# Experts that begin on four images instead of five, closer normings, and places of slots worked out on GpSimd

## Chip, cores and metric

One Trainium2 chip, one of its cores. The metric is device time in microseconds of one execution of the whole program. Beside the measured times there is one profiled execution, whose instructions and transfers are timed one by one; "the trace" means its records. TensorE is written PE, VectorE DVE, ScalarE ACT, GpSimd POOL and SyncE SP.

## What is computed

Eight images of 32 x 32 pixels with 128 channels, so 8192 tokens of 128 values, go through three layers, each added to its input. The part that the change touches is the last one:

```python
x = x + conv(group_norm(x))                     # stage 1
t = tokens(x)
t = t + attention_and_mlp(layer_norm(t))        # stage 2; its MLP: gelu(h2 @ W1.T + b1) @ W2.T + b2
# stage 3, on flat = layer_norm(t), 8192 x 128:
probs = softmax(flat @ router_w.T)              # 8 experts
topk_probs, topk_idx = top_k(probs, 2)          # each token goes to 2 experts
h = silu(flat @ w1[e].T) * (flat @ w3[e].T)     # 341 wide, expert e
t = t + sum over the two experts of gate * (h @ w2[e].T)
```

## The kernel before

The program is a row of blocks; at the end of each, all engines meet. The convolution, the attention, the MLP stage (up to about 622 us) and the expert stage follow each other. All is float32, part of it split into a high and a low half so that three fast products make one exact one. `tok` holds all tokens on the chip.

**MLP stage.** 16 chunks of 512 tokens, two to an image. A loop over n = -3 .. 18 is written out for every engine, so that each engine's order is fixed by hand. In step n, PE multiplies chunk n+1 by the first weights (`up`, L1400 to L1402), turns the normed rows of chunk n+2 (`turn_h`, L1408) and multiplies chunk n by the second weights (`down`, L1417). DVE adds the result of `down` to `tok` (`residual`) and folds the statistics of each finished image (`fold`); ACT then normalises the image into `hx` (`rows`, L1512), PE turns it and makes the router's logits, DVE takes the best two experts (`top`) and works out where in the DRAM buffer `xs` each token's row goes (`spot`, which writes `didx`). Image b is routed in step 2b+3 and placed in step 2b+4. After step 17, `table` works out which rows each slot of the expert stage takes.

GpSimd does two things in this stage. It norms the rows that `turn_h` needs (`norm(m, j)`, L1564, four tiles to a chunk), chunks 0 to 7 ahead of everything else, chunks 8 to 15 later. And it sends each image's rows to `xs` with indirect DMAs (`dispatch(b, j, k)`, L1244): an image has 8 tiles, each tile goes once to its tokens' first expert and once to the second, so 16 dispatches an image. `FIRST` images are sent in this stage, each after its image is placed; a norming follows each pair of dispatches, so that the 32 normings lie among 32 pairs.

**Expert stage.** Rows of `xs` are taken in 136 slots of 128 rows, each of one expert (`SLOTS`, 2 x 64 tiles and 8 for rests). The table puts slots first that need only the first `FIRST` images. `SURE` = 16 FIRST - 7 slots need only those; ahead of the load of slot `SURE` SP waits until everything has been sent. The engines again have a fixed order. For slot n:

- SP loads 128 rows into `xg[n % 8]` (L1826), after PE has turned slot n-8 (`x_turned`) and the places of slot n-8 have been picked (`place_picked`);
- PE turns it (L1892), in the iteration in which it finishes slot n-3; ACT and DVE split it (`xh`, `xl`), PE makes the two hidden products (L1903 to L1905), ACT applies silu, DVE multiplies (L1995), PE turns (L1911), DVE copies (L2000, L2001), PE makes y (L1920), ACT copies it to `yt` (L1971);
- DVE picks the places: `sidx`, one whole number for each of the 128 rows, 2 x token + which of its two experts this is (L2042);
- GpSimd scatters `yt` by `sidx` to the DRAM buffer `mixed` (`scatter`, L1850). In the first iterations it also sends the images that are left: `LEAD` dispatches ahead of the loop, then one ahead of each scatter. `y_free` lets ACT run ahead of the scatters by some ten slots.

The chunks are then put together: SP loads both results of 512 tokens (`load(c)`, 512 KB, L1805), DVE adds the first times its gate to `tok` (`add_first`, L2028), ACT scales the second (L1954), GpSimd adds it (`add`, L1860), and the chunk is stored. `EARLY` = 2 FIRST chunks belong to images whose slots are surely done; they are handled within the last 4 EARLY iterations, from slot `ADD_AT` on, each loaded at iteration `LOAD_AT` + 4c of SP's loop (which is about eight slots ahead of the others). The other 16 - EARLY chunks come after the last scatter, in a tail.

Of the kernel before, what the change touches and what calls it, by code (L numbers as in the profile page):

```python
# [13 lines left out]
P = 128  # L14
# [31 lines left out]

FIRST = 5
SEGS = 3 * EXPERTS + 1  # L50
C_SEG = C_SPARE + EXPERTS
C_SEGC = C_SEG + 9 * SEGS
# [65 lines left out]
def conv_attn_moe(nc, x, w_red, b_red, w_tap, b_tap, n1g, n1b, wq, wkv, wproj, bproj,  # L118
# [4 lines left out]
    with ExitStack() as ctx:  # L123
        def sb(name, shape, dt=F32, scope=ctx):
            return scope.enter_context(nc.sbuf_tensor(name, shape, dt))
# [1109 lines left out]
        dispatched = [sem(f"dispatched{r}") for r in range(NX)]  # L1235
        filled = sem("filled")

        tail = sb("tail", [P, EXPERTS], mybir.dt.int32)
        ex = res[:, 40:44, :].rearrange("p k c -> p (k c)").rearrange("p (t e) -> p t e", e=EXPERTS)
        spare = res[:, 44:53, :].rearrange("p k c -> p (k c)")[:, 0:EXPERTS * ROW].rearrange("p (e c) -> p e c", c=ROW)  # L1240
# [10 lines left out]
        with ExitStack() as ph:  # L1251
# [83 lines left out]
            with nc.Block() as block:  # L1335
# [7 lines left out]
                def _(pe):  # L1343
# [76 lines left out]
                    def step(n):  # L1420
                        has = has_of(n)
                        route = route_of[n] if n in route_of else None
                        mine = W_STEPS[n] if n in W_STEPS else []
                        for g in mine[:1]:
                            turn_weights(g)
                        if has(1):
                            up(n + 1, 0)
                        if route is not None:
                            turn_x(2 * route)
                        if has(1):  # L1430
                            up(n + 1, 1)
                        if has(2):
                            turn_h(n + 2)
                        for g in mine[1:2]:
                            turn_weights(g)
                        if route is not None:
                            turn_x(2 * route + 1)
                        if has(1):
                            up(n + 1, 2)
                        if route is not None:  # L1440
                            logits(2 * route)
                        if has(1):
                            up(n + 1, 3)
                        for g in mine[2:]:
                            turn_weights(g)
                        if route is not None:
                            logits(2 * route + 1)
                        if n in rank_of:
                            ranks(rank_of[n])
                        if has(0):  # L1450
                            down(n)

                    def table():
# [97 lines left out]
                @block.gpsimd  # L1551
                def _(pool):
                    def weights_low(g):
                        _, dst, low = groups[g]
                        w(pool, "w_out", g + 1)
                        pool.tensor_tensor(low, WHOLES[g % len(WHOLES)], dst.bitcast(F32), ALU.subtract).then_inc(S["w_low"], 1)

                    AHEAD = 8

                    def norm(m, j):  # L1560
                        if j == 0:
                            w(pool, "ht_turned", m - 1)
                        t = m * CT + j
                        ins = pool.tensor_scalar(ht[m % 2][:, j, :], res[:, t, :], sc_c2[:, t:t + 1], sc_d2[:, t:t + 1], ALU.mult, ALU.add)  # L1564
                        if j == CT - 1:
                            ins.then_inc(S["ht_ready"], 1)

                    for m in range(AHEAD):
                        for j in range(CT):
                            norm(m, j)  # L1570
                        for g in W_STEPS[m - 3] if m - 3 < 3 else []:
                            if g < 2 * EXPERTS:
                                weights_low(g)
                    for b in range(FIRST):
                        w(pool, "hx_ready", 2 * b + 2)
                        w(pool, "names", b + 1)
                        w(pool, "placed_", b + 1)
                        for j in range(BT):
                            for k in range(2):
                                dispatch(pool, b, j, k)  # L1580
                            m = AHEAD + 2 * b + j // CT
                            if m < CHUNKS:
                                norm(m, j % CT)

                @block.vector
                def _(dve):
# [98 lines left out]

                    def step(n):
                        has = has_of(n)
                        if has(-1):
                            residual(n - 1)
                        if n in fold_of:  # L1690
                            fold(fold_of[n])
                        if has(2):
                            low(n + 2)
                        if n in rank_of:
                            spot(rank_of[n])
                        if n in route_of:
                            top(route_of[n])

# [52 lines left out]
        with ExitStack() as ph:  # L1751
# [28 lines left out]
            FULL = FIRST * BT * 2 + EXPERTS  # L1780
            EARLY = FIRST * BT // CT
            ADD_AT = SLOTS - EARLY * CT
            LOAD_AT = ADD_AT + 7
            remaining = [(b, j, k) for b in range(FIRST, BATCH) for j in range(BT) for k in range(2)]

            def w(eng, name, n):

# [3 lines left out]
            with nc.Block() as block:  # L1791
# [53 lines left out]
                @block.gpsimd  # L1845
                def _(pool):
                    def scatter(n):
                        w(pool, "place_picked", n)
                        w(pool, "y_ready", n)
                        pool.indirect_dma_start(mixed, bass.IndirectOffsetOnAxis(sidx[n % RY][:, :], 0), yt[n % RY][:, :], None  # L1850
                                                ).then_inc(scattered[n % RY], 16)
                        if n >= FREE:
                            pool.wait_ge(scattered[(n - FREE) % RY], 16 * ((n - FREE) // RY + 1))
                            pool.sem_inc(S["y_free"], 1)
# [5 lines left out]
                        pool.tensor_tensor(t1, t1, y[c % YR][:, :, 1, :], ALU.add).then_inc(S["both"], 1)  # L1860

                    pool.sem_inc(S["y_free"], RY)
                    LEAD = 4
                    for d in remaining[:LEAD]:
                        dispatch(pool, *d)
                    for n in range(SLOTS):
# [118 lines left out]
                def _(dve):  # L1985
# [46 lines left out]
                    for n in range(-3, SLOTS):  # L2032
                        if n + 3 < SLOTS:
                            split_x(n + 3)
                        if 0 <= n + 2 < SLOTS:
                            gate_h(n + 2)
                        if 0 <= n + 1 < SLOTS:
                            keep_h(n + 1)
                        if n >= 0:
                            w(dve, "y_free", n)  # L2040

                            dve.scalar_tensor_tensor(sidx[n % RY][:, :], xg[n % R][:, P + 1:ROW], expert_f[:, n:n + 1], xg[n % R][:, P:P + 1],  # L2042
                                                     ALU.is_equal, ALU.add).then_inc(S["place_picked"], 1)
                        if n in range(GATES_AT, GATES_AT + 5):
                            gates_part(n - GATES_AT)
                        if n >= ADD_AT:
                            add_first(*divmod(n - ADD_AT, CT))
# [29 lines left out]
```

## Time and profile before

| what | us |
|---|---|
| three runs | 1171.13, 962.80, 965.01 |
| their median | 965.01 |
| the profiled execution, its own time | 959.23 |
| its span in the trace | 957.4 |

The span runs from the first to the last record; 1.83 us of the execution's time lie around it. One of the three runs stands far from the other two and is not used further.

### The profile page before, as it was taken

To read this page: it belongs to the slowest core of one execution; us is meant where nothing else is said; L and a number is where in the kernel's file an instruction comes from. 1 tells how busy PE (TensorE), PEld (TensorE's weight loads), DVE (VectorE), ACT (ScalarE), POOL (GpSimd) and SP (SyncE) were. 2 spreads that over 40 slices of the span, in tenths; PEclk is the share of its full clock that TensorE was granted. 3 is DMA by queue.
4 is the path that set the end of the run, shared out by engine and by line. 5 is a ranking of instruction groups with operands and counts; after the bars stand their busy time and mean duration, and the time that the engine had idled before them with its cause. 6 is when DMAs were issued, how large, how long until landed. Compare 5 with 4: busy or idle time off the path is not lost. (4 is left out here: it accounts for less than half of the span.)

```text
span 957.4 us, 20229 instructions
## 1 busy us (share of the span) xinstructions
PE 778.9 (81%) x5351; PEld 661.7 (69%) x5351; DVE 621.3 (65%) x2116; ACT 426.9 (45%) x1152; POOL 489.6 (51%) x566
## 2 busy tenths in 40 slices
PE   1589988846898888949978979389999999999960
PEld 1233333236888888838867868379999999988860
DVE  3478998766567777533655555547767777777754
ACT  1234323135666666537644443234444444444433
POOL 0111111115677777956188884057777754455453
PEclk9999999978899999959999898579999999999985
DMA  4200100030000000001011111044333222344436
GB/s 115 78 23 23 30 14 0 1 111 7 2 1 1 2 1 2 1 0 39 28 46 46 46 48 37 0 105 102 86 87 87 85 78 65 87 123 129 117 112 218
DMA packets 59895, 52.27 MB, mean 55 GB/s; under 512 B 9532, under 2 KB 53140, under 8 KB 59796
## 3 DMA queue, kind: packets, MB, share of 16 engines
q1 hardware_dynamic: 45920, 31.76, 12.4%
q0 software_dynamic: 8448, 17.45, 5.4%
q10 hardware_dynamic: 5428, 1.85, 0.8%
q8 instruction: 48, 0.79, 0.4%
q14 instruction: 51, 0.42, 0.1%
HBM read 28.34 MB, written 22.69 MB: 53 GB/s over the span
## 5 line engine op out<-in xcount | busy, mean ns | idle before, releaser
L1850 POOL DMA_INDIRECT mixed<-yt,sidx x136 | 130.5, 959 | 104.8 <-ACT yt L1971 70.5
L1244 POOL DMA_INDIRECT xs<-hx,didx x128 | 124.6, 973 | 81.5 <-POOLq L1335 33.6
L1920 PE MATMUL bank<-w2T,hmt 128*128 (+1 forms) x816 | 115.7, 278 | 0.8 <-DVE hmt L2001 0.8
L597 DVE TENSOR_TENSOR res<-bank,norm 128x512 f32<-128x512 f32 x144 | 95.2, 686 | 24.5 <-PE bank L427 22.8
L1920 PEld LDWEIGHTS bank<-w2T,hmt 128*128 128x128 f32 (+1 forms) x816 | 103.6, 194 | 1.2 <-issue 1.0
L1995 DVE TENSOR_TENSOR hm<-bank,sl 128x342 f32<-128x342 f32 x136 | 70.0, 514 | 43.0 <-ACT sl L1945 32.3
L1971 ACT ACTIVATE yt<-bank 128x128 f32<-128x128 f32 x136 | 37.7, 277 | 133.8 <-PE bank L1920 131.7
L496 POOL TENSOR_TENSOR redu<-redu_full,redu 32x512 fp32r<-32x512 f32 x16 | 20.2, 1276 | 150.3 <-ACT redu L470 150.3
L427 PEld LDWEIGHTS bank<-redu,w_taps 128*128 128x128 f32 x144 | 25.0, 191 | 74.4 <-DVE res L597 44.9
L427 PE MATMUL bank<-redu,w_taps 128*128 128x512 f32 x144 | 63.3, 478 | 15.4 <-DVE res L597 14.2
L1945 ACT ACTIVATE sl<-bank 128x342 f32<-128x342 f32 x136 | 62.1, 456 | 19.9 <-PE bank L1905 6.9
L1911 PE MATMUL bank<-cst,hm 128*128 128x128 f32 (+1 forms) x408 | 67.8, 275 | 0.8 <-issue 0.5
L1417 PE MATMUL bank<-downT,mgv 128*128 128x128 f32 x512 | 65.0, 289 | 0.0
L1989 DVE TENSOR_TENSOR xl<-bank,xh 128x128 fp32r<-128x128 f32 x136 | 39.3, 289 | 36.3 <-ACT xh L1940 35.8
L1417 PEld LDWEIGHTS bank<-downT,mgv 128*128 128x128 f32 x512 | 62.7, 203 | 0.1
L1021 POOL TENSOR_SCALAR sm<-sm,linv 128x192 f32<-128x192 f32 x64 | 48.7, 777 | 19.8 <-DVE linv L1148 19.8
L1911 PEld LDWEIGHTS bank<-cst,hm 128*128 128x128 f32 (+1 forms) x408 | 55.3, 147 | 3.5 <-issue 1.2
L2000 DVE COPY hmt<-bank 128x256 f32<-128x256 f32 x136 | 56.5, 415 | 0.1
L1903 PE MATMUL bank<-w1H,xh 128*128 x136 | 56.2, 413 | 0.2
L391 PE MATMUL bank<-res 128*32 128x512 f32 x384 | 52.9, 624 | 0.8 <-DVE res L597 0.8
L1892 PE MATMUL bank<-cst,xg 128*128 128x128 f32 x136 | 38.6, 284 | 14.4 <-DVE xl L1989 7.8
L1497 ACT ACTIVATE mgv<-bank,col 128x512 f32<-128x512 f32 x64 | 43.6, 688 | 14.7 <-PE bank L1402 13.7
(302 smaller groups left out, 2090.2 us busy)
## 6 DMA issues: line engine op xcount, KB each, us to landing
xg<-xs SPq DMA_DIRECT2D x136, 65.0 KB
res<-mixed SPq DMA_DIRECT2D x16, 512.0 KB, 4.9
stage<-in_x SPq DMA_DIRECT2D x8, 512.0 KB, 4.1
out<-tok SPq DMA_DIRECT2D x10, 256.0 KB, 4.8
mixed<-yt,sidx POOLq DMA_INDIRECT x136
xs<-hx,didx POOLq DMA_INDIRECT x128, 2.3
out<-tok ACTq DMA_DIRECT2D x6, 256.0 KB, 3.8
res<-in_L_ffn_w SPq DMA_DIRECT2D x1, 1364.0 KB, 6.4
```

The source lines that it names most:

```text
L391: ins = pe.matmul(convb[h][rows, :], sel[:, t, rows], prod[t], start=(r == 0), stop=(r == NR - 1), skip_group_check=True)
L427: pe.matmul(tapb[g % TB][:, :], w_taps[:, t * P:(t + 1) * P], redu[s][g // TAPS][:, :], start=True, stop=True).then_inc(S["taps"], 1)
L597: dve.tensor_tensor(prod[t].rearrange("p (h w) -> p h w", w=SIDE), tapb[g % TB][:, :].rearrange("p (h w) -> p h w", w=SIDE), norm[s][:, 16 ...
L1244: pool.indirect_dma_start(xs, bass.IndirectOffsetOnAxis(didx[b % NX][:, j, k:k + 1], 0), hx[b % NX][:, j, :], None).then_inc(dispatched[b ...
L1417: ins = pe.matmul(downb[:, c], gv[n % 2][:, k, c], downT[:, k, :], start=(k == 0), stop=(k == UPS - 1))
L1850: pool.indirect_dma_start(mixed, bass.IndirectOffsetOnAxis(sidx[n % RY][:, :], 0), yt[n % RY][:, :], None).then_inc(scattered[n % RY], 16)
L1903: pe.matmul(o, xh[r][:, :], wh[:, a], start=True, stop=False)
L1911: ins = pe.transpose(hb[0:m, k * P:(k + 1) * P], hm[n % 2][:, a:a + m], ident)
L1920: ins = pe.matmul(yb[n % 2][:, 0:P], hmt[n % 2][0:m, k, :], w2T[0:m, c], start=(k == 0), stop=(k == len(HT) - 1))
L1945: act.activation(sl[n % 2][:, :], h1b[n % 2][:, 0:HIDP], ACT.Silu).then_inc(S["silu"], 1)
L1995: dve.tensor_tensor(hm[n % 2][:, :], h3b[n % 2][:, 0:HIDP], sl[n % 2][:, :], ALU.mult).then_inc(S["h_ready"], 1)
L2000: dve.tensor_copy(hmt[n % 2][:, 0:2, :], hb[:, 0:2 * P].rearrange("p (k c) -> p k c", c=P))
```

## The change

`FIRST` goes from 5 to 4. With it `SURE` goes from 73 to 57, `FULL` from 88 to 72, `EARLY` from 10 to 8 and `ADD_AT` from 96 to 104. Four images (64 dispatches) and, under the name `MORE`, the first half of the fifth (8) are sent in the MLP stage, so 72 instead of 80; 56 instead of 48 are left for the expert stage, 6 instead of 4 of them ahead of its loop. The 32 normings lie among the first 26 pairs of dispatches and come ahead of their pair; from pair 26 on, each dispatch waits until the one before it has landed. The `down` of the last chunk goes to the head of its step, its `residual` and `fold` ahead of the routing of image 6. In the expert stage `sidx` is worked out by GpSimd between the dispatch and the scatter, no longer by DVE. `LOAD_AT` goes from `ADD_AT + 7` to `ADD_AT + 2`.

```diff
-FIRST = 5
+FIRST = 4
@@ MLP stage
+        MORE = [(j, k) for j in range(4) for k in range(2)]
@@ tensor, step(n)
+                        if n == CHUNKS - 1:
+                            down(n)
                         for g in mine[:1]:
                             turn_weights(g)
...
-                        if has(0):
+                        if has(0) and n < CHUNKS - 1:
                             down(n)
@@ gpsimd
-                    AHEAD = 8
+                    AHEAD, NORM_PAIRS = 8, 26
...
+                    def normed(pairs):
+                        return min((CHUNKS - AHEAD) * CT, pairs * (CHUNKS - AHEAD) * CT // NORM_PAIRS)
+
+                    def landed(b, j, k):
+
+                        if j + k:
+                            pool.wait_ge(dispatched[b % NX], 16 * (2 * BT * (b // NX) + 2 * j + k))
+
                     for b in range(FIRST):
                         w(pool, "hx_ready", 2 * b + 2)
                         w(pool, "names", b + 1)
                         w(pool, "placed_", b + 1)
                         for j in range(BT):
+                            for t in range(normed(b * BT + j), normed(b * BT + j + 1)):
+                                norm(AHEAD + t // CT, t % CT)
                             for k in range(2):
+                                if b * BT + j >= NORM_PAIRS:
+                                    landed(b, j, k)
                                 dispatch(pool, b, j, k)
-                            m = AHEAD + 2 * b + j // CT
-                            if m < CHUNKS:
-                                norm(m, j % CT)
+                    w(pool, "placed_", FIRST + 1)
+                    w(pool, "hx_ready", 2 * FIRST + 2)
+                    w(pool, "names", FIRST + 1)
+                    for j, k in MORE:
+                        landed(FIRST, j, k)
+                        dispatch(pool, FIRST, j, k)
@@ vector, step(n)
-                        if has(-1):
+                        if has(-1) and n < CHUNKS:
                             residual(n - 1)
-                        if n in fold_of:
+                        if n in fold_of and n < CHUNKS:
                             fold(fold_of[n])
...
+                        if n == CHUNKS - 1:
+
+                            residual(n)
+                            fold(fold_of[n + 1])
@@ expert stage
-            LOAD_AT = ADD_AT + 7
-            remaining = [(b, j, k) for b in range(FIRST, BATCH) for j in range(BT) for k in range(2)]
+            LOAD_AT = ADD_AT + 2
+            remaining = [(b, j, k) for b in range(FIRST, BATCH) for j in range(BT) for k in range(2)][len(MORE):]
@@ gpsimd, scatter(n)
+                        pool.wait_ge(loaded[n % R], 16 * (n // R + 1))
+
+                        pool.tensor_scalar(sidx[n % RY][:, :], xg[n % R][:, P + 1:ROW], expert_f[:, n:n + 1], xg[n % R][:, P:P + 1],
+                                           ALU.is_equal, ALU.add).then_inc(S["place_picked"], 1)
                         w(pool, "place_picked", n)
                         w(pool, "y_ready", n)
...
-                    LEAD = 4
+                    LEAD = 6
@@ vector, the slots' loop
-                        if n >= 0:
-                            w(dve, "y_free", n)
-
-                            dve.scalar_tensor_tensor(sidx[n % RY][:, :], xg[n % R][:, P + 1:ROW], expert_f[:, n:n + 1], xg[n % R][:, P:P + 1],
-                                                     ALU.is_equal, ALU.add).then_inc(S["place_picked"], 1)
```

## Rows read from the trace of the kernel before

**Rows 1.** Windows: bounds, length, busy PE PEld DVE ACT POOL, clock, DMA share, GB/s
```profile
150.00:200.00 50.00, 35.35 (x198) 13.25 (x196) 40.68 (x103) 10.54 (x18) 5.72 (x5) 0.96 0.00 0
475.00:571.00 96.00, 78.42 (x549) 70.02 (x548) 50.56 (x274) 48.11 (x95) 79.02 (x97) 0.93 0.14 46
571.00:623.00 52.00, 34.95 (x239) 32.10 (x238) 28.29 (x182) 17.08 (x37) 14.38 (x16) 0.70 0.07 21
627.00:743.00 116.00, 115.55 (x877) 114.49 (x878) 79.47 (x273) 50.05 (x165) 83.39 (x89) 0.98 0.35 94
827.00:929.00 102.00, 92.12 (x646) 87.50 (x644) 75.62 (x242) 45.12 (x159) 51.49 (x51) 0.95 0.44 124
```

**Rows 2.** Waits view: who waited for whom, us in total, times, longest
```profile
PEld bank L1408 <- POOL mht L1564: 20.6, 7, 4.5
```

**Rows 3.** Timeline of GpSimd, MLP stage: start us, duration, line, operation [idle <- releaser]
```profile
475.48 1.20 POOL L1244 DMA_INDIRECT xs<-hx,didx  x1 [13.96 <-DVE didx L1669]
...
477.98 0.46 POOL L1564 TENSOR_SCALAR mht<-res,sc_c,sc_d 128x128 f32<-128x128 f32 x1
...
569.40 0.45 POOL L1564 TENSOR_SCALAR mht<-res,sc_c,sc_d 128x128 f32<-128x128 f32 x1
...
588.99 0.96 POOL L1244 DMA_INDIRECT xs<-hx,didx  x1 [0.30 <-issue]
623.52 0.95 POOL L1244 DMA_INDIRECT xs<-hx,didx  x1 [33.57 <-POOLq L1335]
```

**Rows 4.** Timeline of ScalarE at the end of the MLP stage
```profile
621.89 0.63 ACT L1549 ACTIVATE res<-res 128x512 f32<-128x512 f32 x1
```

**Rows 5.** The dispatch line L1244 by itself: DMA to landing
```profile
DMA to landing us min/median/max: 2.3/2.3/3.7
```

**Rows 6.** Timeline, all engines, two releases of GpSimd
```profile
835.34 0.20 DVE L2042 SCALAR_TENSOR_TENSOR sidx<-xg,expert_f 128x1 uint32<-128x1 f32 x1
...
835.83 0.96 POOL L1850 DMA_INDIRECT mixed<-yt,sidx  x1 [1.84 <-DVE sidx L2042]
...
837.06 0.28 ACT L1971 ACTIVATE yt<-bank 128x128 f32<-128x128 f32 x1 [1.01 <-PE bank L1920]
...
838.09 0.96 POOL L1850 DMA_INDIRECT mixed<-yt,sidx  x1 [1.31 <-ACT yt L1971]
```

**Rows 7.** Timeline, start of the expert stage, and GpSimd's last dispatch in it
```profile
634.56 0.28 ACT L1971 ACTIVATE yt<-bank 128x128 f32<-128x128 f32 x1 [1.01 <-PE bank L1920]
...
635.61 0.95 POOL L1850 DMA_INDIRECT mixed<-yt,sidx  x1 [6.08 <-ACT yt L1971]
...
636.87 0.96 POOL L1244 DMA_INDIRECT xs<-hx,didx  x1 [0.31 <-issue]
...
742.93 0.95 POOL L1244 DMA_INDIRECT xs<-hx,didx  x1 [0.30 <-issue]
```

**Rows 8.** Groups of GpSimd by form: its smallest operation
```profile
L2062 POOL MEMSET const-float32-1.0<- 128x1 f32 x1 | 0.1, 98 | 0.0
```

**Rows 9.** Line L1892 (turning x) on PE: ns min/median/max ns, first and last start
```profile
L1892 PE MATMUL bank<-cst,xg x41: 273/274/275, 743.5 to 825.6; 128*128 128x128 f32 x41
```

**Rows 10.** Chain that ended last, in order of time: start us, us, what
```profile
625.47 1.93 DMA xg<-xs
...
628.57 0.28 PE bank L1905
...
634.95 0.16 PE bank L1905
```

**Rows 11.** Timeline, combining region: a load of y, its taker, and the last slot's y
```profile
838.47 1.39 SPq L1805 DMA_DIRECT2D res<-mixed  x1
...
842.90 1.72 DVE L2028 SCALAR_TENSOR_TENSOR tok<-res,gates,tok 128x128 f32<-128x128 f32 x1 [1.51 <-DMA res<-mixed]
...
928.75 0.28 ACT L1971 ACTIVATE yt<-bank 128x128 f32<-128x128 f32 x1 [1.19 <-PE bank L1920]
```

**Rows 12.** Timeline of GpSimd in the tail, one addition of a chunk
```profile
946.22 1.30 POOL L1860 TENSOR_TENSOR tok<-tok,res 128x512 f32<-128x512 f32 x1 [0.75 <-DVE tok L2028]
```

## The prediction

> **What bounds the kernel now.** I read the windows first, then the waits, then the timelines of GpSimd. In the first two thirds of the expert stage PE is busy 115.55 of 116 us [rows 1]: PE is the bound, and 136 slots go by at its pace. The line that turns x starts 41 times from 743.5 to 825.6 us, so one slot takes 82.1 / 40 = 2.05 us [rows 9]. In the last third, where chunks are put together, PE is busy 92 of 102 us and its clock falls to 0.95 [rows 1]. In the MLP stage PE is busy only 78 of 96 us [rows 1], and it waits 7 times for GpSimd's normings, 20.6 us in all [rows 2]: there GpSimd is the bound, since each norming stands behind two dispatches. But the MLP stage has an end of its own, a chain of routing and table on PE, DVE and ACT that leaves GpSimd idle for 33.57 us [rows 3]. The reader should see that GpSimd is the bound in one stretch, has slack in the next, and nearly none in the third.
>
> **MLP stage.** The 32 normings start from 477.98 to 569.40 us, one every 91.42 / 31 = 2.95 us [rows 3]. A dispatch or a scatter takes 0.96 and the next starts 1.26 after it (635.61, 636.87) [rows 7], so a pair costs 2.52 and a norming 0.43 on top. After the change the last norming stands behind 25 pairs and 31 normings: it ends at 475.48 + 25 x 2.52 + 32 x 0.43 = 552.2, against 569.40 + 0.45 = 569.85 before. PE's last `turn_h` can come 17.6 us earlier, and everything up to the end of the stage with it: 621.89 + 0.63 = 622.5 [rows 4] becomes 604.9. PE at full clock is about as fast as this pace, and shorter waits keep its clock, so it may be a few us less. The `down` moved to the head of its step takes work that follows the last norming out of the way: I cost it at nothing, since GpSimd ends later, as follows.
>
> GpSimd issues pair 25 by 475.48 + 26 x 2.52 + 32 x 0.43 = 554.8. Then 12 dispatches each wait for the landing of the one before. A landing takes 2.3 us from the issue [rows 5], and what waits with its transfer for another's semaphore starts 0.75 after the release (`yt` ends at 837.34, the scatter starts at 838.09) [rows 6]; so 3.05 each, from the previous start at 553.5 to 590.1. The first of `MORE` needs no landing (591.4), the other seven take 21.4: the last starts at 612.7 and ends at 613.7. That is 8.8 us later than the other engines. Before, 1.0 us lay between the end of ACT's last work and GpSimd's first dispatch at 623.52 [rows 3, 4]; so this comes at 614.7, **8.8 us earlier**. Half of the gain of the denser normings is thus taken back by 19 waits. Each 0.1 us of one such wait is worth 1.9 us. Below, the wait is 2.3 + 0.3 = 2.6 (then 605.2, a gain of 17.3, with PE's chain right behind); above I take 3.3 (a gain of 4).
>
> **Expert stage, dispatching.** 56 dispatches are left, 6 ahead of the loop, 50 with slots 0 to 49. SP waits for all ahead of slot 57. GpSimd's pair of dispatch and scatter took 2.52 before, longer than PE's 2.05, and nobody minded: 44 pairs ended at 742.93 [rows 7], ahead of need. Now there are 50, each with a place between. The trace has no such operation on GpSimd. Its nearest rows are a memset of 128x1, 0.098 us [rows 8], and the norming of 128x128, 0.46 [rows 3]. It has one column, so I take 0.15, and 0.05 to start. The scatter then waits for the place first: a release of that kind costs 0.29 (`sidx` ends at 835.54, scatter at 835.83), hardly other than the plain 0.30 between two transfers [rows 6, 7]. A pair is then 0.96 + 0.05 + 0.15 + 0.29 + 0.96 + 0.30 = 2.71, say 2.72. Ends: 2.52, if the place vanishes in the gap of 0.30, and 0.96 + 0.05 + 0.44 + 0.75 + 0.96 + 0.30 = 3.46 with the norming's time and the longer release.
>
> [...]
>
> Two things hang on that pair. SP may load slot n only when the place of slot n-8 is picked, and that now comes from GpSimd, in step with its dispatches; so from about slot 14 on PE goes at 2.72 a slot, not 2.05. And slot 57 needs the last dispatch, which is due at the same time. That dispatch is at 636.87 + 48 x 2.72 = 767.4 on the old clock of the trace (before the 8.8 us), landed at 769.7; SP needs about 0.9 for its waits and the reading of the base (an estimate: three times the shortest release of [rows 6], since it waits for all eight counts), and a load 1.93 [rows 10]: slot 57 is turned at 772.5. Before, the y of slot 53 came at 634.56 + 53 x 2.06 = 743.7, and the turn beside it at 743.5 is that of slot 56, three ahead; so slot 57 was turned at 745.5 [rows 7, 9]. **27.0 us later.** Each 0.1 us in the pair is worth 4.8 us.
>
> **Putting together.** Before, the y of slot 135 came at 928.75 [rows 11]. At 2.056 a slot from 634.56 [rows 7] it would be at 912.1: the region costs 16.6 us over PE's pace. The load at 838.47 is taken by DVE at 842.90, after 1.51 us of idling for it [rows 11]; every chunk shows this, since SP issues the load only about one slot ahead of its taker. With `LOAD_AT` five iterations earlier the lead is about six slots, 12 us, against a landing of 4 to 5: these waits go, and with them the falls of the clock. What is left is GpSimd's addition, which held that DVE operation to 1.72 us; I put 0.3 us on each of 8 chunks, 2.4. So 16.6 - 2.4 = **14.2 us less**. DVE's 0.2 us for `sidx` [rows 6] goes too, but PE is the pace: nothing. If the lead does not help, the region costs 8/10 of 16.6 and the gain is 3.3.
>
> **Tail.** Eight chunks instead of six come after the last scatter. One goes by in 1.30 + 0.75 = 2.05 [rows 12]: **4.1 us more**.
>
> **Sum.** -8.8 + 27.0 - 14.2 + 4.1 = +8.1. The span of 957.4 becomes 965.5, the profiled execution's 959.2 becomes 967.3. The two runs near each other stand 3.6 and 5.8 above that execution, so I give 972 for a median.
>
> **Rivals.** *The place is free (not slower).* If it hides in the 0.30 gap, the pair stays 2.52, and 48 x 0.20 = 9.6 us fall away: -1.5, span 955.9, about 962 as a median. It decides from a pair of 2.55 down. For it: a norming of 0.46 us adds only 0.43 to its pair, so the start of an instruction does hide in the gaps. Against: the scatter waits for the place, while no dispatch waits for a norming. A quick landing wait (2.6) would add up to 8.5, to 954.
>
> *The own wait is a long one (much slower).* If the wait for the place costs the 0.75 that `y_ready` costs and not 0.29, the pair is 3.17 and 48 x 0.45 = 21.6 us come on top: span 987, about 994. For it: `yt` shows that a release before a transfer can cost that much [rows 6]. Against: exactly this semaphore, `place_picked`, gave 0.29, with `y_ready` already up, as it will be when PE is ahead.
>
> *The lead of the loads does not help:* 14.2 - 3.3 = 10.9 more, span 976, about 983.
>
> *PE loses its clock while GpSimd paces it.* At the low level (1.2 GHz) one piece of a hidden product took 0.28, at the full one 0.16 [rows 10], so a slot takes 3.6 instead of 2.05, 0.9 over GpSimd's 2.72: over half of the 43 paced slots 19 us, span 985, about 991. Against it: at 35.35 busy of 50 us in even pieces the clock was 0.96; it fell to 0.70 in a stretch with long gaps [rows 1]. The Trainium skill, TensorE: Matmul & The Clock Gate, section "A second HAM failure mode", tells of short idle times between groups of products that alone make the clock go up and down; by that rule this rival is right, and this trace so far speaks against it.
>
> **Numbers.** Forecast 0.48; free place or quick landings 0.20; long own wait 0.15; no help from the lead 0.10; clock 0.07. Median 972, range 956 to 992: from the quickest of the second to near the third. What this measurement can tell from no change is about 2%, 946 to 984. Faster by more than that needs two rivals at once and a shorter MLP stage: 0.06. Slower by more: the long wait, the clock, part of the others: 0.26. Within: 0.68.
>
> **What would show it.** In the changed profile: the last norming near 552; dispatches from 555 on 3.05 apart; first dispatch of the expert stage near 615, with the other engines idle before it; pairs of 2.72 and PE busy about three quarters until slot 57, its clock still near full; no idling of DVE for `res<-mixed` before slot 135; eight additions in the tail, 2.05 apart. I am wrong in mechanism if PE stays busy in the first third of the expert stage, or if the stage begins after 620.

## The result, and the profile after

| | before | after |
|---|---|---|
| median of 10 runs, us | 961.42 | 986.15 |
| profiled execution, its own time | 959.23 | 984.5 |
| its span | 957.4 | 982.7 |

The ratio is 1.026, 95% interval 1.024 to 1.028: slower. The span grew by 25.3 us where +8.1 was forecast; the median, 986.15, for which 972 was given, lies in the stated range of 956 to 992, near its end. In the windows view of the kernel after (bounds, length, busy PE, PEld, DVE, ACT, POOL, clock, DMA share, GB/s), beside [rows 1]:

```profile
475.00:571.00 96.00, 88.85 (x689) 80.14 (x687) 61.14 (x340) 54.70 (x111) 70.88 (x89) 1.00 0.13 41
571.00:623.00 52.00, 19.47 (x122) 17.41 (x123) 19.91 (x125) 12.17 (x26) 20.58 (x23) 0.54 0.14 39
627.00:743.00 116.00, 97.47 (x651) 86.02 (x650) 54.23 (x164) 39.88 (x122) 91.84 (x117) 1.00 0.24 71
...
827.00:929.00 102.00, 100.49 (x767) 97.73 (x766) 74.57 (x218) 47.17 (x165) 75.88 (x100) 1.00 0.39 110
```

PE gained in the MLP stage (88.85 busy for 78.42) and in the region where chunks are put together (100.49 for 92.12). Between them it fell from 115.55 to 97.47, at a granted clock of 1.00: it was not slow, it waited. The timeline of the same kernel, rows of PE, ACT and POOL from the places that matter:

```profile
588.35 3.19 ACT L1516 ACTIVATE hx<-tok,mshift,mrstd 128x128 f32<-128x128 f32 x8 [12.91 <-DMA xs<-hx,didx]
...
590.14 1.09 PE L1371 MATMUL bank<-cst,hx 128*128 128x128 f32 x4 [10.79 <-ACT hx L1516]
...
605.10 0.96 POOL L1246 DMA_INDIRECT xs<-hx,didx  x1 [1.58 <-DMA xs<-hx,didx]
...
607.64 0.63 ACT L1553 ACTIVATE res<-res 128x512 f32<-128x512 f32 x1
...
612.24 1.28 ACT L1990 ACT_TABLE_LOAD   x1 [3.97 <-PEq L1337]
...
612.99 0.96 POOL L1246 DMA_INDIRECT xs<-hx,didx  x1 [6.93 <-POOLq L1337]
...
623.79 0.28 ACT L1999 ACTIVATE yt<-bank 128x128 f32<-128x128 f32 x1 [1.02 <-PE bank L1948]
...
626.22 0.97 POOL L1246 DMA_INDIRECT xs<-hx,didx  x1 [0.31 <-ACT yt L1999]
...
627.24 0.37 POOL L1874 TENSOR_SCALAR sidx<-xg,expert_f 128x1 uint32<-128x1 f32 x1
...
627.88 1.06 POOL L1878 DMA_INDIRECT mixed<-yt,sidx  x1 [0.28 <-POOL sidx L1874]
...
629.24 0.97 POOL L1246 DMA_INDIRECT xs<-hx,didx  x1 [0.30 <-issue]
...
772.82 0.28 ACT L1999 ACTIVATE yt<-bank 128x128 f32<-128x128 f32 x1 [1.01 <-POOLq L1882]
...
778.95 0.28 ACT L1999 ACTIVATE yt<-bank 128x128 f32<-128x128 f32 x1 [1.00 <-PE bank L1948]
...
949.37 0.28 ACT L1999 ACTIVATE yt<-bank 128x128 f32<-128x128 f32 x1 [1.42 <-PE bank L1948]
```

Read it in three steps.

*The end of the MLP stage.* ACT may not write image 7's rows into `hx` before image 3's dispatches, in the same buffer (four buffers, 7 mod 4 = 3), have landed; it waits 12.91 us, and PE 10.79 behind it. Then ACT is done with the stage at 608.27, but nobody goes on until 612.24: GpSimd's last dispatch had ended at 606.06.

*The pair.* From 626.22 to 629.24 is one pair of dispatch and scatter with the place between them: 0.97, 0.37 for the place, 0.28 of waiting for its release, 1.06 for the scatter, 0.30. With the short start between dispatch and place it is 3.02 us; before it was 2.52 [rows 7].

*The slots.* The `yt` rows are the y of slots 0, 52, 54 and 135 (counted from the first). Slots 0 to 52 took 149.0 us; at PE's own 2.06 a slot [rows 7, 9] it would be 107.1. So 41.9 us of the loss were there before slot 57 was due. Who held SP's loads, in the waits view for SP's queue (total, times, longest):

```profile
SPq L1813 <- POOL sidx L1874: 142.0, 119, 2.9
```

SP is told by GpSimd's place that slot n-8 is done with, so the pair is the pace as long as there are dispatches to pair with scatters. At the end of that stretch, the chain that ended last (start, us, what), where slot 57 waits for the last dispatch:

```profile
771.38 2.30 DMA xs<-hx,didx
773.86 0.27 SPq L1849
774.59 1.80 DMA xg<-xs
776.43 0.33 PE bank L1920
```

One cut of the span serves for all that follows: the y of slot 0; what slots 0 to 54 take over the 111.2 us of PE's own pace (54 x 2.06); slots 54 to 135; from there to the end. Before: 634.6, +0.0, 183.0, 28.7. After: 623.8, **+44.0**, 170.4, 33.3. The differences, -10.8, +44.0, -12.6 and +4.7, are the 25.3 us.

### The profile page after: what moved, and what is told of

It reads as the page before. It is cut to its first block and busy times, and to the rows that moved or that the text cites. A ratio compares the mean times of both kernels' runs of the same rounds, so it can differ in the third digit from the quotient of the medians.

```text
span 982.7 us, 20230 instructions
## 1 busy us (share of the span) xinstructions
PE 780.2 (79%) x5351; PEld 651.7 (66%) x5351; DVE 607.6 (62%) x1980; ACT 429.3 (44%) x1152; POOL 556.4 (57%) x702
## 3 DMA queue, kind: packets, MB, share of 16 engines
q1 hardware_dynamic: 44864, 31.24, 11.6%
## 5 line engine op out<-in xcount | busy, mean ns | idle before, releaser
L1878 POOL DMA_INDIRECT mixed<-yt,sidx x136 | 144.2, 1061 | 56.4 <-POOL sidx L1874 48.4
L427 PEld LDWEIGHTS bank<-redu,w_taps 128*128 128x128 f32 x144 | 25.3, 193 | 73.3 <-DVE res L597 44.9
L1419 PE MATMUL bank<-downT,mgv 128*128 128x128 f32 x512 | 60.9, 277 | 0.8 <-DVE tok L1699 0.8
L1419 PEld LDWEIGHTS bank<-downT,mgv 128*128 128x128 f32 x512 | 58.5, 192 | 1.1 <-DVE tok L1699 1.0
L1874 POOL TENSOR_SCALAR sidx<-xg,expert_f 128x1 uint32<-128x1 f32 x136 | 52.9, 389 | 6.4
```

Source lines behind the costliest of these rows:

```text
L427: pe.matmul(tapb[g % TB][:, :], w_taps[:, t * P:(t + 1) * P], redu[s][g // TAPS][:, :], start=True, stop=True).then_inc(S["taps"], 1)
L1419: ins = pe.matmul(downb[:, c], gv[n % 2][:, k, c], downT[:, k, :], start=(k == 0), stop=(k == UPS - 1))
L1874: pool.tensor_scalar(sidx[n % RY][:, :], xg[n % R][:, P + 1:ROW], expert_f[:, n:n + 1], xg[n % R][:, P:P + 1], ALU.is_equal, ALU.add).then ...
```

## Experiments

Twelve kernels, each run beside the kernel before. Spans are those of the profiled executions (before 957.4), ratios those of the measured times to the kernel before's. Kernels whose MLP stage is the same differ by up to 2.2 us in the first y (before, e2 and e4: 634.6 to 636.4; after, e1, e6, e11 and e12: 623.1 to 625.3), so a difference of spans is good to some 2 us, while pairs and stalls within one trace are much closer.

| kernel | y of slot 0 | slots 0-54 over PE's pace | slots 54-135 | rest | span | ratio, 95% |
|---|---|---|---|---|---|---|
| before | 634.6 | 0.0 | 183.0 | 28.7 | 957.4 | 1 |
| after | 623.8 | 44.0 | 170.4 | 33.3 | 982.7 | 1.026 (1.024-1.028) |
| e1 after, place on VectorE | 625.3 | 21.9 | 170.8 | 32.3 | 961.5 | 1.003 (1.001-1.004) |
| e2 before, place on GpSimd | 634.9 | 37.3 | 188.5 | 29.9 | 1001.7 | 1.043 (1.041-1.045) |
| e3 after, no landing waits | 611.7 | 44.2 | 170.5 | 33.7 | 971.2 | 1.014 (1.012-1.016) |
| e4 before, LOAD_AT | 636.4 | 0.1 | 171.7 | 28.4 | 947.8 | 0.988 (0.986-0.990) |
| e5 before, three parts | 611.2 | 0.0 | 172.5 | 28.4 | 923.3 | 0.965 (0.962-0.968) |
| e6 after, place ahead of dispatch | 623.1 | 40.7 | 171.7 | 33.1 | 979.8 | 1.028 (1.024-1.031) |
| e7 after, landing waits in image 3 only | 619.7 | 44.0 | 170.5 | 33.5 | 978.9 | 1.024 (1.021-1.027) |
| e8 e3 with place on VectorE | 609.8 | 22.1 | 170.3 | 32.1 | 945.4 | 0.989 (0.986-0.992) |
| e9 before, 26 pairs | 614.3 | 0.1 | 182.0 | 28.4 | 935.9 | 0.978 (0.976-0.981) |
| e10 e5, last down in its old place | 613.4 | 0.0 | 171.9 | 28.4 | 924.9 | 0.967 (0.965-0.970) |
| e11 e1 with a memset between | 623.7 | 21.9 | 170.5 | 31.9 | 959.1 | 1.001 (1.000-1.003) |
| e12 e1 with a tensor_scalar between | 623.5 | 33.5 | 170.6 | 32.6 | 971.3 | 1.015 (1.012-1.017) |

**e1: the place back on VectorE.**

```diff
 def scatter(n):                                  # GpSimd
-    pool.wait_ge(loaded[n % R], 16 * (n // R + 1))
-    pool.tensor_scalar(sidx[n % RY][:, :], ...).then_inc(S["place_picked"], 1)
     w(pool, "place_picked", n)
...
+    w(dve, "y_free", n)                          # VectorE, as before
+    dve.scalar_tensor_tensor(sidx[n % RY][:, :], ...).then_inc(S["place_picked"], 1)
```

> The kernel after, with the slot's place worked out on VectorE again, as before; all else stays. Theory A (the place lengthens GpSimd's pair of dispatch and scatter, and the last dispatch sets slot 57): the pair falls from 3.02 to 2.52, the last dispatch comes 48 x 0.50 = 24 us earlier, slot 57 is turned near 752 in place of 776.4, and the span falls from 982.7 to about 957 (24 us, and up to 2 more from a GpSimd with less to do in the combining region). Rival B (the last dispatch is late for the landing of the transfers or for FIRST = 4, and the place hides): the pair and the span stay, 978 to 983.

The span was 961.5, 21.2 us less, where A had 24 to 26; the last dispatch went out at 748.85 in place of 771.38. Theory A stands, B is out. In the timeline of e1:

```profile
734.41 0.28 ACT L1995 ACTIVATE yt<-bank 128x128 f32<-128x128 f32 x1 [1.02 <-PE bank L1944]
...
748.85 0.95 POOL L1246 DMA_INDIRECT xs<-hx,didx  x1 [0.30 <-issue]
...
754.05 0.47 PE L1916 MATMUL bank<-cst,xg 128*128 128x128 f32 x1 [19.68 <-DMA xg<-xs]
...
755.40 0.49 PE L1927 MATMUL bank<-w3H,xh 128*128 x1
755.68 0.49 PE L1928 MATMUL bank<-w3H,xl 128*128 x1
...
758.42 0.28 ACT L1995 ACTIVATE yt<-bank 128x128 f32<-128x128 f32 x1 [2.32 <-PE bank L1944]
```

The windows view of e1 from that turn to the y of slot 54 (its columns are those of the kernel after's above):

```profile
754.00:758.00 4.00, 3.95 (x16) 3.75 (x17) 1.55 (x5) 0.73 (x2) 1.81 (x2) 0.50 0.40 111
```

Now PE keeps its own pace up to slot 53 and then stands for 19.68 us in one piece, for slot 57's rows. Behind that wait its granted clock is 0.50, the low level, and the y of slot 54 comes 4.36 us after the turn of slot 57 and not 2.53 as in the kernel after: 1.8 us more. The 21.9 us are thus a wait of another kind: it comes from FIRST = 4 with its 56 dispatches (e8 below has 22.1 of it without any landing wait). The two don't add: in the kernel after, the places make PE so late that it stands only 1.39 us for slot 57's rows.

**e2: only the place on GpSimd.** The same lines, moved the other way in the kernel before:

```diff
 def scatter(n):                                  # GpSimd
+    pool.wait_ge(loaded[n % R], 16 * (n // R + 1))
+    pool.tensor_scalar(sidx[n % RY][:, :], ...).then_inc(S["place_picked"], 1)
     w(pool, "place_picked", n)
...
-    w(dve, "y_free", n)                          # VectorE
-    dve.scalar_tensor_tensor(sidx[n % RY][:, :], ...).then_inc(S["place_picked"], 1)
```

> The kernel before, with the place on GpSimd between the two transfers as the only part of the change. Theory A1 (SP may load slot n only after the place of slot n-8, so PE goes at GpSimd's pace as long as dispatches are paired with scatters): 44 pairs of 3.02 put the place of slot 44 near 767, the y of slot 52 comes near 775 in place of 742, 33 us later, and the span is about 990. Rival A2 (only the wait of SP for all dispatches costs, and here it stands at slot 73): the last dispatch moves 22 us, from 743 to 765, is landed before slot 73 is wanted, and the span stays near 957 to 961.

The span was 1001.7. A1 is right and A2 out: slot 52 came at 779.3 (775 expected), +37.3, with the wait for all dispatches standing 16 slots further on. The other 7 us of the 44 I had not forecast: slots 54 to 135 took 5.4 more than before, and the rest 1.2. They lie where GpSimd has the additions to do as well; what makes them isn't shown.

**e3: no landing waits.**

```diff
-    if b * BT + j >= NORM_PAIRS:
-        landed(b, j, k)
...
     for j, k in MORE:
-        landed(FIRST, j, k)
         dispatch(pool, FIRST, j, k)
```

> The kernel after without its 19 waits for the landing of the dispatch before, in the MLP stage. Theory C (these waits keep image 3's buffer of hx from image 7, whose routing ends the stage, and hold up the end of the block): the stage's last work on ScalarE moves from 608.3 to about 597.5 (the 10.8 us that PE waited for hx), GpSimd follows within 1 us, the expert stage starts near 598.5 in place of 613.0, and the span falls by 14.5 to 968. Rival D (the waits lie beside the routing chain and only GpSimd's own late end costs): the expert stage starts 3 to 5 us earlier, span 978. Rival E (dispatches back to back lengthen the landings and take the gain back): span 982.

971.2, 11.5 us less (C had 14.5, D 4 to 5); the first y came 12.1 earlier. In the timeline of e3 both gaps are gone, as theory C had it, though ACT's last work ends at 599.27 and not at 597.5: PE turns image 7 without a wait, and ACT goes on 0.26 after its last work in the stage:

```profile
581.37 1.09 PE L1371 MATMUL bank<-cst,hx 128*128 128x128 f32 x4
...
598.64 0.63 ACT L1553 ACTIVATE res<-res 128x512 f32<-128x512 f32 x1
599.53 1.28 ACT L1987 ACT_TABLE_LOAD   x1 [0.26 <-PEq L1337]
```

**e7: landing waits for image 3 alone**, so only the second of these two edits:

```diff
     for j, k in MORE:
-        landed(FIRST, j, k)
         dispatch(pool, FIRST, j, k)
```

> The kernel after, with the landing waits kept for the 12 pieces of image 3 and dropped for the 8 of MORE. Theory L (the block cannot end before some 7 us after GpSimd's last transfer; in the kernel after and in the run with the place on VectorE 6.93 us lay between that end and the next dispatch): the last dispatch ends near 596.7, GpSimd is free at 603.6, ahead of ScalarE's last work at 608.3, and the expert stage starts near 609.3 in place of 613.0; span 979. Rival M (the 4 us are code loading or another fixed cost of the block's end): it starts at 612 to 613, span 982. By either, the wait of image 7's rows for image 3 (10.8 us) stays.

978.9, and the first dispatch at 609.12: theory L by its numbers. The measured ratios of e7 and the kernel after overlap, so the reading rests on the trace. The timeline of e7:

```profile
595.83 0.96 POOL L1246 DMA_INDIRECT xs<-hx,didx  x1 [0.30 <-issue]
...
607.50 0.63 ACT L1553 ACTIVATE res<-res 128x512 f32<-128x512 f32 x1
608.38 1.28 ACT L1989 ACT_TABLE_LOAD   x1 [0.26 <-PEq L1337]
609.12 0.96 POOL L1246 DMA_INDIRECT xs<-hx,didx  x1 [12.33 <-POOLq L1337]
```

The last dispatch ends 9 us earlier and the gap of 3.97 is gone, while image 7 is as late as before. So the waits of MORE cost 3.9 us by the block's end (612.99 less 609.12); once they are gone, those of image 3 cost 7.7 by the buffer (e7 less e3). Why a block ends only 6.2 us after GpSimd's last transfer has been issued isn't shown; that it does here is (after, e1, e6, e11 and e12 each had 6.9 between that end and GpSimd's next dispatch, and none of the runs whose last dispatch came early had the gap).

**e4: only the earlier loads**, in the kernel before:

```diff
-LOAD_AT = ADD_AT + 7
+LOAD_AT = ADD_AT + 2
```

> The kernel before, with the loads of the combining region issued five iterations earlier (LOAD_AT = ADD_AT + 2) as the only part of the change. Theory F (the waits of VectorE for the loaded y were most of the 16.6 us that the region lost to PE's pace): y of slot 135 comes 11 to 14 us earlier than 928.75, the span falls from 957.4 to 943 to 947. Rival G (what the region loses is GpSimd's additions and the port they share with VectorE): the span falls by 3 or less, to 954.

Slots 54 to 135 took 171.7 in place of 183.0, 11.3 less; the first y happened to come 1.9 later, so the span fell by 9.6. The y of slot 135 came 9.4 earlier, and the span was 947.8. By that late start each lies just outside what F gave (11 to 14, and 943 to 947), but both are far from G's 3 or less: theory F. In the waits view of e4, VectorE's line for the loaded y (before it had 19.5 us in 10 waits):

```profile
DVE tok L2028 <- DMA res<-mixed: 8.7, 3, 7.5
```

What is left over PE's pace (81 x 2.056 = 166.5) is 5.2 us for 10 chunks, and 3.9 for 8 in the kernel after: half a microsecond a chunk. It isn't the clock, which in the kernel after was 1.00 in that region (868 to 945 us). There, the longest of VectorE's additions (L2056) lies beside one of GpSimd's and takes 1.52 us in place of 0.34; that this is what delays the slots is likely and not shown.

**e9: only the normings among 26 pairs**, with the function `normed` of the change:

```diff
     for j in range(BT):
+        for t in range(normed(b * BT + j), normed(b * BT + j + 1)):
+            norm(AHEAD + t // CT, t % CT)
         for k in range(2):
             dispatch(pool, b, j, k)
-        m = AHEAD + 2 * b + j // CT
-        if m < CHUNKS:
-            norm(m, j % CT)
```

> The kernel before with the normings spread over 26 pairs of transfers in place of 32 as the only part of the change (no landing waits, the last down where it was). Theory (GpSimd's normings held PE, and the stage's end follows the last norming): the last norming ends near 552 in place of 569.9, the MLP stage ends 17 to 24 us earlier, and all of it reaches the end: span 934 to 940. Rival (the earlier end was due to the last down moved ahead): span 950 or more.

935.9, 21.5 us less; the last norming started at 551.7. This is the largest gain in the change.

**e5: the parts that gain, together.** The kernel before with e9's and e4's edits and the moved down:

```diff
 def step(n):                                     # PE; VectorE's residual and fold follow
+    if n == CHUNKS - 1:
+        down(n)
...
-    if has(0):
+    if has(0) and n < CHUNKS - 1:
         down(n)
```

> The kernel before with three parts of the change: normings among 26 pairs, the last down at the head of its step, and LOAD_AT = ADD_AT + 2. The place stays on VectorE, experts begin on five images, and no dispatch waits for a landing. Theory (each of these parts gains by itself, and nothing that follows takes it back): the MLP stage ends near 599.5 in place of 622.5, as in the run without the landing waits, GpSimd starts the expert stage near 600.5, and the span is 947.8 (the run with LOAD_AT alone) minus 23 = 925. Rival (the earlier start is eaten later, since 80 dispatches end only about 10 us before the stage and slots come sooner than their dispatches): the span is 935 to 948.

923.3, as the theory had it; median 925.6 beside 959.2 of the kernel before, a ratio of 0.965 (0.962 to 0.968). PE is busy 138.00 of 138 us from 605 on (the windows view of e5):

```profile
605.00:743.00 138.00, 138.00 (x1057) 136.69 (x1056) 96.11 (x330) 59.82 (x198) 100.14 (x105) 0.98 0.35 93
```

**e10: e5 with the last down in its old place**, without the lines just shown.

> e5_best_parts with the last down where it was, at the end of its step: the moved down by itself. Theory (it is worth next to nothing, as the prediction had it): span 923 to 926. Rival (with GpSimd no longer late, PE's last step is on the path, and the down ahead of the routing of image 7 takes its time out of the end): 3 us or more longer, 926 to 930.

924.9, within the theory's 923 to 926. The first y came 2.2 us later, no more than it differs between kernels with the same MLP stage, and the intervals of the ratios overlap: whether the moved down gains 2 us or nothing stays open.

**e8: e3 with the place on VectorE**, the edits of e3 and e1 together in the kernel after.

> The kernel after without its landing waits and with the place on VectorE: what differs from e5_best_parts is FIRST = 4 with 8 more dispatches, so that 56 and not 48 are left for the expert stage, slot 57 and not 73 waits for the last, and eight chunks and not six come after the last scatter. Theory (the two costs add: 24.1 us for the place, 11.5 for the landing waits, and FIRST = 4 by itself holds slot 57 by some 20 us, since 49 pairs of 2.52 end when slot 57 is already wanted): span 971.2 - 24 = 947, and 22 us above e5_best_parts. Rival (the waits overlap, so that PE catches up once the place is away): span 930 to 938.

945.4, 22.1 over e5, of which the wait for slot 57 is 22.1, the putting together 2.2 less, the tail 3.7 more, the start 1.4 less. Both costs are there, as the theory had it: 971.2 less 945.4 is 25.8 for the place, and 24.1 had been put on it. That is what FIRST = 4 with MORE (and LEAD = 6) costs by itself.

**e6: the same instructions in another order.**

```diff
     for n in range(SLOTS):
+        place(n)          # the wait for the load and the tensor_scalar, out of scatter(n)
         if LEAD + n < len(remaining):
             dispatch(pool, *remaining[LEAD + n])
         scatter(n)
```

> The kernel after, with the place of slot n worked out on GpSimd ahead of the dispatch of that iteration and not between dispatch and scatter; the count of instructions is the same. Theory J (0.28 us of the pair's 3.02 is the scatter's wait for the place's release, which hides behind a dispatch): the pair is 0.37 + 0.17 + 1.01 + 0.30 + 0.96 + 0.05 = 2.86, the last dispatch comes 48 x 0.16 = 8 us earlier, and the span is about 975. Rival K (the order does not matter, GpSimd pays 0.5 us for a small operation wherever it stands): pair 3.02, span 980 to 983.

The timeline of e6, GpSimd:

```profile
651.40 0.37 POOL L1874 TENSOR_SCALAR sidx<-xg,expert_f 128x1 uint32<-128x1 f32 x1
651.94 1.06 POOL L1246 DMA_INDIRECT xs<-hx,didx  x1 [0.16 <-issue]
653.30 0.97 POOL L1880 DMA_INDIRECT mixed<-yt,sidx  x1 [0.31 <-issue]
654.32 0.37 POOL L1874 TENSOR_SCALAR sidx<-xg,expert_f 128x1 uint32<-128x1 f32 x1
```

The pair is 2.92 (2.86 by J, 3.02 by K). The scatter is back at 0.97, and the dispatch, which now stands behind the place, takes 1.06: the 0.10 belongs to whichever transfer follows the small operation. The scatter no longer waits for the place, as J had it, but the order is worth 0.11 us a pair and not 0.16. The last dispatch went out 5.9 us earlier; the span fell by 2.9 only. Nearly all the rest went to PE's clock. The turn of slot 57 in e6, from its timeline, and the window behind it:

```profile
770.69 0.47 PE L1923 MATMUL bank<-cst,xg 128*128 128x128 f32 x1 [2.96 <-DMA xg<-xs]
```

```profile
771.00:774.00 3.00, 3.00 (x13) 2.94 (x13) 1.06 (x3) 0.73 (x2) 2.34 (x5) 0.50 0.39 108
```

PE stood 2.96 us there (1.39 in the kernel after) and went on at the low level: the y of slot 54 came 4.33 after that turn in place of 2.53, and the next four slots took 9.2 in place of 8.2. These 2.8 us are what lies between 5.9 and the 2.9 found, near enough. The measured ratio can't be told from the kernel after's, so all of this rests on the trace.

**e11 and e12: a small operation that nobody waits for.** In e1, ahead of each scatter:

```diff
 def scatter(n):
+    pool.memset(idle[:, n:n + 1], 0.0)                                                                      # e11
+    pool.tensor_scalar(idle[:, n:n + 1], cst[:, C_ONES:C_ONES + 1], 0.0, 1.0, ALU.is_equal, ALU.add)        # e12
     w(pool, "place_picked", n)
```

> The kernel with the place on VectorE (e1), and on GpSimd ahead of each scatter a memset of 128x1 into a column that nobody reads: no wait hangs on it. It measures what any small operation between two transfers costs. Theory N (the transfer behind an operation takes 0.1 us more, and the operation its own time): 0.96 + 0.05 + 0.10 + 0.16 + 1.06 + 0.30 = 2.63 for a pair, slot 57 5 us later than in e1, span 966.5. Rival O (an operation this short hides in the 0.30 between two transfers): pair 2.52 and span 961.5, as e1.

> As e11, but with an operation of the place's kind and shape (tensor_scalar, 128x1, two operations; constant scalars, float output, into a column that nobody reads), on which nothing waits. Theory P (the place's 0.37 is what a tensor_scalar of one column costs on GpSimd, and 0.12 the wait for its release): 0.96 + 0.05 + 0.37 + 0.16 + 1.06 + 0.30 = 2.90, slot 57 18 us later than in e1, span 979 to 980. Rival Q (the 0.37 comes from scalars read from the buffers or from the output as whole numbers): the operation takes 0.15 or less, pair 2.68 at most, span 969 or less.

The timeline of GpSimd in e11, and behind it in e12:

```profile
653.78 0.95 POOL L1246 DMA_INDIRECT xs<-hx,didx  x1 [0.30 <-issue]
654.72 0.12 POOL L1873 MEMSET idle<- 128x1 f32 x1
655.04 0.96 POOL L1876 DMA_INDIRECT mixed<-yt,sidx  x1 [0.19 <-issue]
656.30 0.96 POOL L1246 DMA_INDIRECT xs<-hx,didx  x1 [0.30 <-issue]
```

```profile
653.63 0.97 POOL L1246 DMA_INDIRECT xs<-hx,didx  x1 [0.30 <-issue]
654.64 0.23 POOL L1873 TENSOR_SCALAR idle<-cst 128x1 f32<-128x1 f32 x1
655.04 1.06 POOL L1876 DMA_INDIRECT mixed<-yt,sidx  x1 [0.17 <-issue]
656.40 0.96 POOL L1246 DMA_INDIRECT xs<-hx,didx  x1 [0.30 <-issue]
```

The memset hides wholly in the 0.30 between two transfers: the pair is 2.52, the stall 21.9 as in e1, and the span 2.4 us shorter than e1's, 1.7 of it because the first y came earlier. Rival O, and theory N is out: an operation between transfers does not have one fixed price. The tensor_scalar makes the pair 2.77, 48 x 0.25 = 12.0 us expected of it and 33.5 - 21.9 = 11.6 found. It takes 0.24, neither the 0.37 of P nor the 0.15 of Q. So the place's 0.50 splits into 0.25 for such an operation between transfers with constants, about 0.13 for its scalars from buffers and its output in whole numbers (these two weren't parted), and about 0.12 for the scatter's wait on its release, which e6 took away.

**The change as a ladder of spans.** Each step is one of the kernels above less the one before it: before 957.4; normings among 26 pairs, e9, **-21.5**; LOAD_AT, e10, **-11.0**; the moved down, e5, **-1.6**; FIRST = 4 with MORE, e8, **+22.1**; the landing waits, e1, **+16.1**; the place on GpSimd, after, **+21.2**. The rung of the moved down is below what two traces can tell. In another order the place is worth 44.3 (e2 less before): there PE has no wait for slot 57 that could lie beside it, and 7 us of another kind come on top. The landing waits come out at 11.5 when the place is on GpSimd (after less e3) and at 16.1 here, but 3.4 of these 4.6 us lie in when the first y came (e1 1.5 later than after, e8 1.9 earlier than e3), and the measured ratios give 11.6 and 12.9 us: that their worth depends on the order isn't shown.

## Why the prediction was wrong

Slower was the forecast, by 8.1; it was 25.3. The step that failed is **"Expert stage, dispatching"**, the term of 27.0 us, and in it the price of a pair. All the rest together missed by 0.2 us, partly by luck:

- *MLP stage* (-8.8; measured -10.8 at the first y). The last norming ended at 551.0 for 552.2. But two errors cancel here. A landing wait took about 2.6 from start to start, the lower bound given, and not 3.05; MORE's last dispatch ended at 606.06, for the 605.2 named for that case. The gain of 17.3 that should have come with it did not: the expert stage's first dispatch came at 612.99 and not near 607. Two waits were missed: the block ends some 6 us after GpSimd's last transfer (e7 against after, 3.9), and image 7's rows wait for image 3's buffer (e7 less e3, 7.7 us). The second could be read in the code of `rows`, the first in no row of before, where GpSimd idled for 33.57 [rows 3].
- *Expert stage, dispatching* (+27.0; measured +44.0). The mechanism was right: the pair is the pace from the first slots on, and slot 57 is freed by the last dispatch (e1, e2). The own wait was the 0.29 forecast (0.28). The place was not: 0.37 for 0.15, and with it the next transfer is 0.10 longer. So the pair was 3.024 for 2.72, and 48 of them 14.6 us more. Another 2.1 us are a misread row. The turn at 743.5, beside the y of slot 53, was taken for slot 56's; it is slot 57's. The line of turns up to there, and the y that follows, both of before:

```profile
L1892 PE MATMUL bank<-cst,xg x58: 273/274/477, 625.9 to 743.5; 128*128 128x128 f32 x58
```

```profile
745.73 0.28 ACT L1971 ACTIVATE yt<-bank 128x128 f32<-128x128 f32 x1 [1.01 <-PE bank L1920]
```

It is the 58th turn, so that of slot 57, and the y of slot 54 lies 2.25 behind it (2.53 in the kernel after). Slot 57 was thus turned at 743.5 and not 745.5, 108.9 us after the first y; in the kernel after it was 152.6, 43.7 more. The sum closes: 27.0 + 14.6 + 2.1 + 0.3 = 44.0. For the place, the nearest rows were a memset of 0.098 [rows 8] and a norming of 0.46 [rows 3]; I took the value by size (one column), but the right neighbour was the one of the same kind: e12's 0.24 stands beside e11's 0.11 at the same size. The longer transfer could have been read too: in the timeline of before, the dispatch behind a norming takes 1.01 and not 0.96.

```profile
478.60 1.01 POOL L1244 DMA_INDIRECT xs<-hx,didx  x1 [0.17 <-issue]
```

- *Putting together* (-14.2; measured -12.6): right that the earlier loads take the waits away (e4). What is left is half a microsecond a chunk, and 0.3 was put on it as GpSimd's addition beside VectorE; the trace fits that cause, no run parts it.
- *Tail* (+4.1; measured +4.7): right; nine additions come after the y of slot 135 and not eight, but before there were seven and not six, so two more all the same; the later ones are 2.06 apart.

The rivals. *The place is free* is false for this place, but e11 shows that its mechanism is real for an operation of 0.11. *The own wait is a long one* is false, though its pair, 3.17, and its span, 987, are near what came. *The lead does not help* is false (e4). *PE loses its clock* is false for this kernel: with short idle times in every slot, PE was at 97.47 busy of 116 us at a granted clock of 1.00. What the Trainium skill tells under that name (TensorE: Matmul & The Clock Gate, "A second HAM failure mode"), that short idle times between groups of products made the clock of another kernel go up and down, thus isn't borne out here. A longer idle time does count: after e1's wait of 19.68 the pieces of a hidden product follow each other at 0.28, which is the low level, and not at 0.16, and e6 shows the same behind one of 2.96.

What the runs give as GpSimd's own time for a small operation, all 128x1: 0.11 for a memset, 0.24 for a tensor_scalar with constants and 0.37 with scalars from buffers and output in whole numbers.

## What to carry to other kernels

Before moving an operation to an engine with "slack", write down who waits for that engine's semaphore: here SP's loads came to hang on GpSimd's pair, and half a microsecond in it cost 21 to 44 us. Price an unseen operation by a row of its kind before one of its size. And a change of several parts should be run part by part: this one was slower by 2.6%, with parts in it that together are 3.5% faster. And before adding up to a slot's time, count the rows up to it: one turn taken for its neighbour was 2.1 us here.

## What the runs showed of the hardware

- A memset of 0.11 us between two indirect transfers of GpSimd cost nothing (pair 2.52), a tensor_scalar of 0.24 cost 0.25 (2.77). The transfer behind the memset took 0.96, the one behind a tensor_scalar 1.06, whether it was a scatter or a dispatch (e6, e11, e12).
- In five kernels the block's end waited until about 6.2 us after GpSimd's last indirect transfer had been issued (after: 606.06 to 612.24), though it lands 2.3 us after its start [rows 5]; where 11 us lay between that transfer and the end of ScalarE's work, nothing was seen of it (e7). The cause is open.
- A dispatch that waits for the landing of the one before starts 2.6 us after it ((605.10 - 586.83) / 7 for those of MORE), 0.3 more than the landing of 2.3 [rows 5].
- After PE had stood 2.96 us (e6) or 19.68 us (e1) for slot 57's rows, its granted clock was 0.50 for the next 3 to 4 us, and the y of slot 54 came 1.8 us later behind the turn; after 1.39 us (the kernel after) it was not (2.53 from turn to y, clock 1.00 over 776 to 779).
